# TensorE's program written out for eight blocks of rows instead of a loop

## The diff under test

The loop over blocks 1 to 6 and the separate last block become one Python loop, so that the same instructions of each block stand one after the other in TensorE's program. `body` and all waits and matmuls in it are the same; the block number becomes a constant in place of a register. No other engine's program changes.

```diff
             body(0, first=True)
             pe.wait_ge(h_parts, H_STEPS + 1)
             pe.matmul(h_psum, ones[:], h_part[:], start=True, stop=True).then_inc(h_added, 1)
-            with pe.Fori(1, NB - 1) as b:
-                body(b)
-            body(NB - 1, ahead=False)
+            for b in range(1, NB):
+                body(b, ahead=b < NB - 1)
             pe.wait_ge(rare_ready, 1)
```

## The computation

```python
h = jnp.maximum(_layernorm(x, axis=-1), 0.0)
wh1 = h @ a[:D, :]
wh2 = h @ a[D:, :]
e = wh1 + wh2.T
e = jnp.where(e > 0, e, 0.2 * e)
scores = jnp.where(adj > 0, e, -9e15)
attention = softmax(scores, axis=1)
out = x + relu(attention @ h)
```

## Where the time went without the edit

| | |
|---|---|
| time, median of 3 | 723.35 us (722.7 to 723.36) |
| the profiled execution: time, span | 722.93 us, 721.2 us |
| TensorE busy: matmuls, weight loads | 630.4 us (87%), 613.5 us (85%) |
| ScalarE, VectorE, GpSimd busy | 588.2 us (82%), 558.5 us (77%), 312.2 us (43%) |
| products (L680), transposes (L667) | 8192 matmuls, 528.2 us; 2048 matmuls, 166.6 us |
| software DMA queue (the matrix) | 67.13 MB written, 99.8% of the 16 engines' span |
| read from HBM | 272.70 MB, 381 GB/s over the span |
| chain that ended last | PE 86%, DVE 7%, issue 5%, ACT 2% |

### Profiler output for the unedited kernel

One profiled execution on the slowest core, in us unless ns is written; L12 is line 12 of the kernel. 1 busy time (PEld: TensorE's weight loads), 2 busy tenths in 40 slices (PEclk: granted clock), 3 DMA queues, 4 the chain that ended last, 5 costly groups with the idle time before them and its releaser, 6 DMA issues.

```text
span 721.2 us, 23466 instructions
## 1 busy us (share of the span) xinstructions
PE 630.4 (87%) x10372; PEld 613.5 (85%) x10372; DVE 558.5 (77%) x890; ACT 588.2 (82%) x591; POOL 312.2 (43%) x351
## 2 busy tenths in 40 slices
PE   0119899999999799979999799969999799999994
PEld 0004599999999799979999899969998799999993
DVE  3993898978888488848887588848887588888886
ACT  1504699989997899969997799969997799979970
POOL 3873888526533453316533453316533553351000
PEclk9999999999999999989999899999999899999997
DMA  7998999999999999999999999999999999999920
GB/s 141 103 105 81 96 89 85 103 107 107 107 119 112 107 107 107 124 107 107 107 120 111 107 107 107 124 107 107 107 120 111 107 107 108 123 107 107 110 31 17
DMA packets 80942, 75.14 MB, mean 104 GB/s; under 512 B 4416, under 2 KB 80320, under 8 KB 80832
## 3 DMA queue, kind: packets, MB, share of 16 engines
q0 software_dynamic: 69632, 67.13, 99.8%
q1 hardware_dynamic: 11200, 6.36, 3.8%
HBM read 272.70 MB, written 2.10 MB: 381 GB/s over the span
## 4 chain that ended last, share of the span: by engine, by line
PE 86%; DVE 7%; issue 5%; ACT 2%; POOL 0%; ACTq 0%; POOLq 0%; DVEq 0%
PE acc L680 66%; PE turned L667 16%; PE acc L729 2%; PE acc L731 2%; ACT last L637 2%; DVE mean L773 1%; DVE h L775 1%; DVE s L796 1%; DVE var L779 1%; DVE work L784 1%; DVE s_raw L794 1%; DVE quo L789 1%; DVE last L914 0%; DVE s_parts L798 0%; DVE s_parts L803 0%
## 5 line engine op out<-in xcount | busy, mean ns | idle before, releaser
L617 ACT ACTIVATE work<-s_row,t 128x1024 int8<-128x1024 f32 x512 | 547.7, 1150 | 36.4 <-DVE work L856 18.5
L680 PE MATMUL acc<-val,work 128*128 128x130 f16 x8192 | 528.2, 221 | 1.5 <-issue 1.5
L680 PEld LDWEIGHTS acc<-val,work 128*128 128x128 fp8e5 x8192 | 493.1, 98 | 1.9 <-issue 1.9
L438 POOL DMA_DIRECT2D edges<-in_adj x256 | 183.5, 719 | 294.2 <-PE turned L667 243.7
L855 DVE TENSOR_TENSOR work<-turned,work 128x512 int32<-128x512 int32 x256 | 176.7, 690 | 131.0 <-PE turned L667 127.6
L667 PE MATMUL turned<-ident_b,edges 128*128 128x128 bf16 x2048 | 166.6, 222 | 54.7 <-DMA edges<-in_adj 25.4
L667 PEld LDWEIGHTS turned<-ident_b,edges 128*128 128x128 bf16 x2048 | 130.7, 99 | 55.7 <-issue 54.9
L860 DVE TENSOR_TENSOR seen<-turned,seen 128x512 int32<-128x512 int32 x256 | 175.1, 684 | 0.0
L856 DVE SCALAR_TENSOR_TENSOR work<-work,turned 128x512 int32<-128x512 int32 x256 | 173.4, 677 | 0.0
L637 ACT ACTIVATE last<-acc 128x390 f32<-128x390 f32 (+1 forms) x42 | 15.5, 479 | 22.6 <-PE acc L680 22.6
L450 POOL TENSOR_TENSOR last<-last,coef 128x2080 f32<-128x2080 f32 x7 | 25.8, 3680 | 3.5 <-ACT last L637 3.3
(11 more groups left out here) (106 smaller groups left out, 193.4 us busy)
## 6 DMA issues: line engine op xcount, KB each, us to landing
edges<-in_adj POOLq DMA_DIRECT2D x256, 256.0 KB, 41.2
last<-in_x SPq DMA_DIRECT2D x8, 256.0 KB, 16.2
out<-last SPq DMA_DIRECT2D x8, 256.0 KB, 10.6
h<-in_x SPq DMA_DIRECT2D x2, 512.0 KB, 4.6
a_b<-in_L_gnn_a SPq DMA_DIRECT2D x1, 64.0 KB, 7.2
h<-in_x SPq DMA_DIRECT2D x1, 0.5 KB, 8.1
```

Of the source, the lines that this page charges most:

```text
L438: pool.dma_start(edges[:, v, g], adj_rows[:, b * GTILES + g, :, v * SCOLS:(v + 1) * SCOLS]).then_inc(slot_in[v], 16)
L617: ins = act.activation(side[:, :, c], s_row[:, b * ROWS:(b + 1) * ROWS], ACT.Sign, bias=t[:, chunk:chunk + 1], scale=1.0)
L680: ins = pe.matmul(acc[:, bank, o:o + 2 * W], mask[:, k * P:(k + 1) * P, c], (val1, val2)[m][:, u * PAIR + c, :], start=u == 0 and c == 0 a ...
```

## Measured

Change in run time: -0.76%.

The written-out program takes 718.06 us (median of 5 runs, 717.04 to 720.16) against 723.35 us: ratio 0.9924, 95% interval 0.9899 to 0.995. The profiled execution took 718.06 us with a span of 716.4 us. The span fell by 4.8 us, and so did the end of TensorE's last matmul: by the timelines it lies at 704.81 + 5.70 = 710.51 us before and 700.03 + 5.70 = 705.73 us after. The 10.7 us behind it are the same in both.

What follows compares the result with a forecast made beforehand. TensorE's program bounds the kernel today, the matrix transfers next: landing near 690 us plus 13 us gives 703 us, plus one or two for the clock; against 710.5 us, with 10.7 us behind unchanged, about 6 us gained: 717 us, 80% 710 to 721.

Steps and rivals of the forecast that it cites:

- each of five steps back: Between blocks, TensorE's loop step: a wait of up to 5.1 us plus a fallen clock, 7.3 us each, some 36 us for five.
- a saturated transfer: Matrix transfers served a backlog: 107 GB/s and share 1.12 while TensorE stood, loads taking 48.2 us to land late in the kernel.
- the last landing: End of the matrix transfers: the last loads land near 690 us, and the change does not move that.
- 13 us of TensorE's work behind it: After the last landing: turns of four units and masked products of six, 224 matmuls, 13 us, to 703 us.
- the 10.7 us behind TensorE's end: Kernel's tail after TensorE's last matmul: 10.7 us, claimed to stay.
- one share until the end: Stretch from 685 us: the share drops from 1.05 to 0.21, so 0.21 x 19 / 1.05 = 4 us to the last landing.
- the allowance for the clock: TensorE's work after the last landing: a microsecond or two added for a clock that has fallen.
- on TensorE alone: TensorE's end with the steps back removed and transfers left aside: near 690 us, not expected to be reached.
- The feared opposite: Last 13 us take twice as long, short waits keeping the clock low; landing near 692 us, end 726 us; slower: 0.06.

## Review

### Why the prediction was right, and where it was off

**The main cause.** TensorE's loop cost it 36 to 39 us, but the transfers of the matrix let the kernel end only about 5 us earlier. With a quarter of the loads left out, the written-out program took 684.79 us and the loop 723.49 us; with all loads the written-out program takes 718.06 us. So the change removed the loop's cost whole, and all but some 5 us of it came back late in the kernel: as 23 waits for slots of the matrix, 25.7 us in all, and as a clock at its lower level behind three of them (a granted 0.56, 0.61 and 0.66 in the 3.6 to 4.0 us from their ends). The few us that remain were not taken apart. A loop over two blocks, which steps back twice in place of five times, took 719.91 us, beside 719.3 us for the written-out program and 722.97 us for the loop on the same chip: where the loads are the limit, two steps back cost next to nothing.

**The price of the loop.** The prediction put each of five steps back at 7.3 us, read from the matmuls missing in a stretch: a wait of 5.1 us and a clock at its lower level behind it. With a quarter of the loads left out for both programs, so that neither waited for a slot between blocks 1 and 7, the loop cost 38.7 us, or 7.7 us each; the profiled executions give 36.2 us, or 7.2 us each. So the step was right. What the 5.1 us consist of was not isolated. They are no shorter when a load lands after 9 us in place of 48 us, which rules out a wait for a long queue of loads to empty; but the DMA engines were nearly as busy in those waits as before, so a part played by that traffic is not ruled out. The Trainium skill's page "Runtime: NRT & Kernel Launch", section "Instruction fetch mechanics", says that fetching ahead is purely sequential and that a taken branch out of the small window has to fetch its target first. The trace agrees as far as it goes: the instruction queue moved 92 packets before and 83 after, nine fewer for five steps back. And in each of the five waits of the kernel before, one packet of 16 KB on that queue begins 2.3 to 2.4 us after TensorE stopped and takes 0.9 to 1.0 us; TensorE goes on 1.7 to 1.9 us after its end. It stands out in the rate of one such wait, 314.49 to 319.54 us in 40 slices (the 235):

```profile
GB/s 89 122 122 89 105 81 130 114 114 81 122 89 122 97 114 97 89 122 235 89 97 81 114 114 97 89 122 89 130 105 89 114 81 130 114 97 97 89 122 122
```

No run varied the fetch, so that it makes the wait is likely and not shown.

**The limit behind it.** The prediction read a saturated transfer from three things: a share of 1.12 and 107 GB/s that did not dip while TensorE stood still, and a time to landing of 48 us. That held. With the quicker TensorE the rate stayed at 107 GB/s and the time to landing grew to 65 us; with a quarter of the loads gone it fell to 9 us and the waits at the slots disappeared. Where loads pace it, TensorE takes a slot every 9.94 us, from which an estimate of the rate of reading is 1024 x 1024 x 4 B / 9.94 us = 422 GB/s. The Trainium skill's page "DMA: Bandwidth & Descriptors", section "Specifications", gives the ceiling of the fabric on the side of the on-chip memory as 435 GB/s. No run here shows that this ceiling is what binds: the 422 GB/s are read, and on that side only a quarter of them, 107 GB/s, are written.

**The end.** The prediction laid the last landing near 690 us, 13 us of TensorE's work behind it, one or two for the clock, and the 10.7 us behind TensorE's end as they were; against the old end of 710.5 us that made 6 us of gain and a time of 717 us. In the changed kernel the last slot was complete at 692.62 us. Its first turn starts at 692.71 us after a wait of 0.38 us, and TensorE ends 13.0 us later, at 705.7 us. In the kernel before, the last slot was complete at 693.19 us, but its first turn started 4.3 us after that, without a wait:

```profile
697.49 0.61 PE L667 MATMUL turned<-ident_b,edges 128*128 128x128 bf16 x8
```

The two turns lie 4.78 us apart, and that is the whole gain: the transfers ended where they had, within 0.6 us, and TensorE now waits for them where it came late before. So the work behind the landing was exact, and the landing was put over 2 us too early. The estimate took one share until the end. In fact the transfers fade out; the DMA row of the changed kernel from 672 to 704 us, in 40 slices of 0.8 us (busy share in tenths, then GB/s):

```profile
DMA  9999999999998765555555422000000000000000
GB/s 105 127 99 104 109 112 130 132 131 151 153 161 113 97 85 67 63 65 65 69 56 53 54 19 19 1 0 0 0 20 0 0 0 0 0 0 0 0 20 0
```

For the last 6 us or so only half of the engines' time is taken, at 65 GB/s. That some engines are done while others still have a part of the last slots would look like this, but the view gives only the mean of all. In this execution the allowance for the clock was not needed, so two errors partly cancelled, and the 1 us between 717 and 718.06 us is in part luck. One figure on the way was loose too: "on TensorE alone" the end was put near 690 us, where 723.35 - 36 is 687 us; the written-out program that did not wait for slots took 684.79 us.

**The feared opposite.** The prediction's way to no gain was that short waits hold the clock at its lower level through the last 13 us, which then take twice as long. Its 726 us does not follow from its own numbers: 692 + 2 x 13 + 10.7 is a span of 728.7 us. That the clock stays low to the end did not happen, but a part of it did in another execution. In the one shown, the granted clock was 1.00 from 484.63 to 567.20 us, where the waits were 2.1 us at most, and fell for a while behind waits of 2.25, 3.00 and 2.29 us, to 0.83 from 680 to 690 us behind the last of them. When the same kernel was run and profiled again, the wait before the last slot was 1.94 us, and the clock fell right behind it, to 0.56 from 692.7 to 696 us. TensorE took 14.6 us from the first turn of the last slot to its end there, in place of 13.0 us: the microsecond or two that the prediction had allowed. The two executions, in this order:

```profile
484.63:567.20 82.57, 74.61 (x1280) 73.42 (x1281) 61.14 (x100) 71.20 (x72) 32.13 (x38) 1.00 1.12 111
680.00:690.00 10.00, 8.60 (x123) 8.63 (x124) 5.54 (x9) 5.64 (x6) 0.00 (x0) 0.83 0.67 85
692.70:696.00 3.30, 3.30 (x38) 3.30 (x35) 1.89 (x3) 0.00 (x0) 0.00 (x0) 0.56 0.00 0
```

The length of a wait alone does not decide it: in that second execution waits of 3.05 and 2.39 us left the clock at 1.00.

### What to carry to other kernels

Before pricing the removal of a wait on the busiest engine, look at what runs on while that engine stands: transfers whose rate does not dip during the wait are serving a backlog, and then the gain is only the distance between today's end and the end that their last landing allows. The time from issue to landing is the gauge: 48 us late in this kernel, against 9 us where a quarter of the loads was left out, tells a backlog from none. The DMA share alone does not: it was still 1.03 where loads landed after 9 us and TensorE did not wait for a slot. And a sum of unexplained waits that stays the same, 25.4 us in 5 waits and 24.9 us in 23 here, can have changed its cause completely; count the waits and look at their spacing.

### What was not expected of the hardware

The step back of TensorE's loop cost 5.0 to 5.2 us with a long queue of loads and with a short one alike (a load landing 48 or 9 us after its issue), and 5.4 and 5.6 us when the loop body was two blocks. The granted clock fell behind a wait of 3.00 us in one execution of the written-out program, and stayed at 1.00 behind a wait of 3.05 us at the same slot in another. The matrix's last slots landed over about 6 us at half the DMA share, which puts the end of the transfers behind where the steady rate would have it.
